# Moving the next element's pieces to other steps in the two cross-attention blocks with 64-dim heads

## What was changed

The plan, the steps of VectorE and `out_step` change; no instruction is added or left out. In L2_ca the second part of the keys and the first part of the queries come a step earlier and the last values go from step 6 to step 11, behind the key transposes. In L3_ca the context halves, queries, keys and transposes take other steps, cnorm goes from step 2 to step 1, the key rotation from steps 9 to 12 to steps 10 to 12, the last values behind the key transposes at step 15, and the output projection from step 5 to step 6. As the order of the pieces differs, some of them land in the other bank.

```diff
     "L2_ca": dict(
-        plan={0: ["CT0", "CT1"], 1: ["XT", "KP0"], 2: ["KP1"], 3: ["QP0"], 4: ["QP1"], 5: ["V0"], 6: ["V1"],
-              8: ["QT0"], 9: ["QT1", "KT1"], 10: ["KT0"]},
+        plan={0: ["CT0", "CT1"], 1: ["XT", "KP0", "KP1"], 2: ["QP0"], 4: ["QP1"], 5: ["V0"],
+              8: ["QT0"], 9: ["QT1", "KT1"], 10: ["KT0"], 11: ["V1"]},
         dve={0: ["norm"], 3: ["ksq"], 4: ["kss"], 5: ["qsq"], 6: ["qss", "rsq"], 7: ["qsc", "ksc"]},
         pool={},
         out_step=3, lag=2, s_banks=4, t_banks=2, w_banks=[7, 5], out_bank=7),
...
     "L3_ca": dict(
-        plan={1: ["XT"], 2: ["QP0"], 3: ["QP1"], 4: ["CT0"], 6: ["CT1"], 7: ["KP0"], 8: ["KP1"], 9: ["V0"],
-              10: ["V1"], 11: ["QT0"], 12: ["QT1"], 13: ["KT0"], 14: ["KT1"]},
-        dve={0: ["norm"], 2: ["cnorm"], 9: ["kr0"], 10: ["kr1"], 11: ["kr2"], 12: ["kr3"]},
+        plan={2: ["XT"], 3: ["CT0"], 4: ["QP0"], 5: ["QP1"], 7: ["CT1"], 9: ["KP0", "KP1"], 10: ["V0"], 13: ["QT0", "QT1"],
+              14: ["KT0", "KT1"], 15: ["V1"]},
+        dve={0: ["norm"], 1: ["cnorm"], 10: ["kr0"], 11: ["kr1"], 12: ["kr2", "kr3"]},
         pool={4: ["qr0"], 5: ["qr1"], 6: ["qr2"], 7: ["qr3"], 8: ["qr4"], 9: ["qr5"]},
-        out_step=5, lag=4, s_banks=3, t_banks=2, w_banks=[7, 3], out_bank=7),
+        out_step=6, lag=4, s_banks=3, t_banks=2, w_banks=[7, 3], out_bank=7),
```

## What the kernel has to compute

```python
x = _rmsnorm(latents, s1)
q, k, v = x @ wq_c, inputs @ wk_c, inputs @ wv_c      # as einsums, by head
q, k = (_qk_norm(q), _qk_norm(k))
logits = jnp.einsum('bqhd,bkhd->bhqk', q, k) * scale  # k, v repeated 4 times over the heads
latents = latents + (softmax(logits) @ v) @ wo_c
```

```python
h = _rmsnorm(hidden_states, ln1_w)
kv = _rmsnorm(kv_states, ln1_w)
q, k, v = h @ Wq, kv @ Wk, kv @ Wv
q = _apply_rope(q, cos_q, sin_q)
k = _apply_rope(k, cos_k, sin_k)
scores = jnp.einsum('bhqd,bhkd->bhqk', q, k) / math.sqrt(HD)
probs = jax.nn.softmax(scores + attention_mask)
hidden = residual + (probs @ v) @ Wo
```

## Where the time went without the edit

| | |
|---|---|
| time, median of 3 | 1979.64 us (1979.53 to 1983.88) |
| profiled execution | 1980.68 us, span 1978.9 us |
| TensorE matmul busy | 1754.9 us, 89% |
| VectorE / ScalarE / GpSimd busy | 1303.2 / 853.5 / 705.1 us |
| L2_ca, 1118 to 1146 us: TensorE busy | 27.02 of 28 us |
| L3_ca, 1719 to 1754 us: TensorE busy | 32.40 of 35 us |
| L3_ca, from one norm of an element's rows to the next | 1683.03, 1719.97, 1756.94 us |

### One profiled run, no edit

The page is one execution under the profiler, slowest core; times in us unless marked ns, Lnnn a source line. Parts: engine busy times, 40 slices in busy tenths (PEclk is TensorE's granted clock), DMA queues, the critical chain, the costliest instruction groups (busy, mean ns, idle before and its releaser), DMA issues.

```text
span 1978.9 us, 35132 instructions
## 1 busy us (share of the span) xinstructions
PE 1754.9 (89%) x11058; PEld 1238.7 (63%) x11058; DVE 1303.2 (66%) x3302; ACT 853.5 (43%) x2497; POOL 705.1 (36%) x796
## 2 busy tenths in 40 slices
PE   5979998889997879988899999997988989999998
PEld 4756665679976667555674544684445855555567
DVE  5867667411137877888665556896778966657665
ACT  3645554333335633665334344342332445445431
POOL 2325555220022334776423333330001335545543
PEclk9989999789998989999999999998999999999999
DMA  4100000388861001002100020101001000000200
GB/s 172 37 26 13 12 8 16 115 294 325 319 223 64 0 1 32 33 31 74 69 12 13 16 71 0 54 1 64 0 0 50 27 1 13 23 11 11 75 1 19
DMA packets 37005, 115.13 MB, mean 58 GB/s; under 512 B 3344, under 2 KB 23728, under 8 KB 29728
## 3 DMA queue, kind: packets, MB, share of 16 engines
q1 hardware_dynamic: 34352, 107.33, 15.3%
q0 software_dynamic: 2544, 6.43, 1.0%
HBM read 99.34 MB, written 14.40 MB: 57 GB/s over the span
## 4 chain that ended last, share of the span: by engine, by line
PE 42%; DVE 19%; issue 18%; POOL 13%; ACT 5%; DMA 2%; POOLq 0%; DVEq 0%; SPq 0%; ACTq 0%
POOL arena L2062 10%; PE ps L1044 7%; PE ps L1084 4%; PE ps L1194 4%; PE ps L1206 4%; PE ps L849 3%; PE ps L977 2%; PE ps L955 2%; PE ps L844 2%; PE ps L922 2%; PE ps L889 1%; ACT arena L1322 1%; PE ps L829 1%; PE ps L894 1%; DVE rstd L1518 1%
## 5 line engine op out<-in xcount | busy, mean ns | idle before, releaser
L2062 POOL TENSOR_TENSOR arena<-arena,rinv 112x375 f32<-112x375 f32 (+1 forms) x448 | 370.9, 829 | 469.5 <-DVE rinv L1727 458.7
L922 PEld LDWEIGHTS ps<-cst,arena 112*125 112x125 f32 (+1 forms) x1408 | 185.4, 181 | 167.9 <-issue 81.9
L922 PE MATMUL ps<-cst,arena 112*125 112x112 f32 (+1 forms) x1408 | 243.9, 291 | 38.6 <-POOL arena L2062 35.5
L1322 ACT ACTIVATE arena<-ps,negmax 112x375 f32<-112x375 f32 (+1 forms) x384 | 190.6, 502 | 159.9 <-DVE negmax L1722 159.6
L1736 DVE COPY arena<-ps 125x336 f32<-125x336 f32 x384 | 190.5, 497 | 41.7 <-PE ps L922 40.3
L1722 DVE TENSOR_REDUCE negmax<-ps 112x1 f32<-112x375 f32 (+1 forms) x288 | 158.2, 549 | 69.3 <-PE ps L894 61.4
L1322 ACT ACTIVATE arena<-arena,negmax 112x112 f32<-112x112 f32 (+1 forms) x256 | 125.5, 491 | 137.8 <-DVE negmax L1711 92.5
L1044 PE MATMUL ps<-h_split_sb,w_split_sb 128*128 128x448 f32 x768 | 171.9, 371 | 7.7 <-POOL w_split_sb L2138 2.9
L844 PE MATMUL ps<-wat,arena 128*125 128x256 f32 (+1 forms) x608 | 153.5, 390 | 8.9 <-ACT arena L1266 7.5
L1044 PEld LDWEIGHTS ps<-h_split_sb,w_split_sb 128*128 128x128 f32 x768 | 145.1, 191 | 23.7 <-POOL w_split_sb L2138 4.9
L844 PEld LDWEIGHTS ps<-wat,arena 128*125 128x125 f32 (+1 forms) x608 | 108.9, 188 | 43.2 <-issue 20.2
(11 more groups left out here) (225 smaller groups left out, 3254.0 us busy)
## 6 DMA issues: line engine op xcount, KB each, us to landing
wml<-in_wm_L_moe SPq DMA_DIRECT2D x21, 1028.0 KB, 7.7
wml<-in_wm_L_moe SPq DMA_DIRECT2D x21, 1024.0 KB, 8.3
craw<-in_ctx SPq DMA_DIRECT2D x32, 375.0 KB
wml<-in_wm_L_m SPq DMA_DIRECT2D x3, 3072.0 KB, 13.9
wat<-in_wa_L_ca SPq DMA_DIRECT2D x2, 2560.0 KB, 10.0
wml<-in_wm_L_m SPq DMA_DIRECT2D x2, 2048.0 KB, 9.5
keys_hbm<-arena SPq DMA_DIRECT2D x8, 375.0 KB
arena<-keys_hbm SPq DMA_DIRECT2D x8, 375.0 KB
```

What stands on the lines that cost most here:

```text
L922: last = nc.tensor.transpose(ps[0:blk.kp, T_BANK + s % blk.t_banks, o:o + S], buf[:, i * blk.nk + q * blk.kp:i * blk.nk + (q + 1) * blk.kp ...
L1322: last = go(probs[0:S, s % blk.nprobs, i * nk:(i + 1) * nk], src[:, i * nk:(i + 1) * nk], ACT.Exp, scale=-1.0 if blk.mask == "input" else ...
L2062: pool.tensor_tensor(p3, p3, r3, ALU.mult).then_inc(scaled, 1)
```

## Forecast, written ahead of the run

TensorE was taken to set the pace, with gaps, in both cross blocks with 64 dims. L3_ca's loop at 13 us and L2_ca with both starts at about -2 us were given as +10 us: 1989 us, range 1972 to 1998.

## Measured

Change in run time: +0.88%.

The changed kernel takes 2001.84 us (median of four, 1997.6 to 2002.88) against 1981.76 us before (four, 1979.53 to 1985.66), so the medians lie 20 us apart. The ratio is 1.0088, 95% interval 1.0046 to 1.0129, which is about 17 us slower (9 to 26). Its profiled execution took 1997.6 us, with a span of 1995.8 us.

What follows compares the result with a forecast made beforehand.

Steps and rivals of the forecast that it cites:

- the longer start of the blocks: Start of L2_ca and L3_ca: longer, but counted with L2_ca's trade of waits into about -2 us in all.
- the sum for the loop of L3_ca: L3_ca's loop: 3.9 - 1.5 - 1.7 + 1.5 = 2.2 us slower an element, 13 us for six elements behind a transfer.
- the waits for the second context half and the rotated queries would go: L3_ca on TensorE: steps put between these pairs remove both waits, 0.9 + 0.8 us an element.
- cnorm at step 1 would hit the transfer harder: L3_ca: VectorE's context norm, moved from step 2, stops earlier for the late context and holds step 2's maxima behind it.
- 3.9 us of work out of the shadow less 1.5 us of work moved in: L3_ca: two query projections leave the transfer's time, about 3.9 us; first context half and last values enter, about 1.5 us.
- the key rotation a step later would cost 1.5 us an element: L3_ca on VectorE: first part, 2.2 us, falls between step 10's scores and the last maximum; 1.5 us estimated lost.
- the two waits traded for one at the query transposes: L2_ca: waits before output projection and scores gained, as much lost at query transposes; about -2 us with both blocks' starts.

## Afterwards

### Why the prediction was wrong

The forecast was slower, 1989 us in a range of 1972 to 1998 us; measured were 2001.84 us, 20 us above the kernel before where 9 were forecast. The direction held. Two steps failed above all: the longer start of the blocks got no price of its own and was counted into a gain of 2 us, and the sum for the loop of L3_ca had no term for TensorE's clock.

**The main cause.** In L3_ca, cnorm (VectorE's norm of the context) stands a step earlier and the transposes of the first context half stand directly behind it, but the context it reads still lands 6 us after the last maximum of the element before. TensorE waits there for 1.3 us on average (6.6 us over five elements, the longest 1.8 us), its clock falls to 1.2 GHz, for some 3 us in three of the five and almost 7 us in two, and an element takes 39.2 us in place of 36.95 us. With the context issued about one element earlier and nothing else moved, an element took 35.9 us at full clock and the kernel 1985.15 us, the same as before the change (ratio 1.0000, 0.9981 to 1.0020). From the first scores of L3_ca to the last it was 270.9 us then, against 288.7 us in the changed kernel and 277.7 us before: in the loop the late transfer cost all that was lost, and what the order gains besides.

**The step that failed most: that the longer start of both blocks fits into L2_ca's gain, about -2 us together.** The start of L3_ca alone, up to its first scores, grew from 18.3 to 26.6 us, +8.2 us. The first element's pieces follow the order of the plan, and that order now has the context ahead of the queries, while cnorm for the first element comes behind all the residual updates on VectorE: 5.90 us of waiting and then eight projections at half clock (5.89 us in place of 3.69 us). With 22 matmuls that nobody reads in that wait, and the context issued early, the start took 24.2 us, so at least 2.4 us are the clock. The rest, at most 5.8 us, is the order: the start's mean granted clock was 0.95 with these matmuls, above the 0.91 of before (0.78 in the changed kernel), and TensorE has two more waits of 1.7 us in it, for the rotated queries and the rotated keys. The start had been argued without looking at its rows.

**That the waits for the second context half and the rotated queries would go: right.** Both are gone from the loop's waits, as is that for the turned keys. They were put at 1.7 us an element; with the late transfer out of the way the new order is 1.1 us an element faster than the undisturbed elements of before (35.9 against 36.95 us).

**That cnorm at step 1 would hit the transfer harder, because the query projections no longer fill its time: right as a mechanism, wrong in its terms.** It was priced as 3.9 us of work out of the shadow less 1.5 us of work moved in. The changed kernel with 7 matmuls that nobody reads put into the wait had the transfer as late and the clock at 1.00, and its elements took 37.0 us. So the wait costs at most 1.1 us an element (37.0 against 35.9 us). The other 2.2 us (39.2 against 37.0 us) are the half clock, a term that the sum did not have at all, although the trace of before had one element of 39.94 us at a clock of 0.91 beside four of 36.95 us at 1.00. The Trainium skill, "TensorE: Matmul & The Clock Gate", section "HAM oscillation — how this bites in real kernels", describes such a loop: a matmul kernel whose TensorE waits for a transfer in every tile and starts each tile at the low clock. The trace here agrees, with a fall in every element after the change. The waits that it shows for that kernel are about 3 to 5 us long; here the fall came with waits of 1.2 to 1.8 us, and the measurement decides.

**That the key rotation a step later would cost 1.5 us an element: not borne out.** With the transfer early, TensorE had no wait for the rotation in the loop, and the score matmuls stood at most 0.3 us an element longer for the maxima. The rotation itself was shorter too: its first part took 594 ns an instruction, in place of the 782 ns that the price rests on.

**L3_ca's loop, 2.2 us an element and 13 us forecast:** 39.2 against 36.95 us is 2.2 us too, and from the first scores to the last it was 11.0 us (277.7 to 288.7 us), against a trace of before that had lost 3 us to one fall of the clock. That is luck and not a confirmation. The measured 2.2 us are 1.1 us gained by the order, at most 1.1 us of wait and 2.2 us of half clock. In the forecast, work out of the shadow at 2.4 us and a rotation at 1.5 us stood where the clock was missing.

**L2_ca:** forecast a small gain, the two waits traded for one at the query transposes. The trade is as forecast (7.5 us gone, 7.5 us added). In the trace of the changed kernel the block was 1.1 us shorter; changed alone it made the kernel 1.0025 times as long (1.0004 to 1.0047), about 5 us, with the clock at 0.97 in the block. One wait of up to 1.5 us an element replaces several of at most 0.8 us, and the clock falls behind some of them.

The forecast's own parts, +13 and -2 us, add up to 11 and not to the 10 us given, which changes nothing here. The sum by the profiled executions, +11.0 in L3_ca's loop, +8.2 in its start and -1.1 in L2_ca, is 18.1 us; their spans differ by 16.9 us, as the blocks that did not change differ by some us in either direction. The rest to the 20 us of the medians is not in a trace, and the ratio's interval of 9 to 26 us leaves open whether there is one. L2_ca's clock, which varied from trace to trace, is one place for it; that is argued, not shown.

### What to carry to other kernels

A wait's price on TensorE is its length and what the clock does afterwards: several waits below a microsecond at full clock can be cheaper than one of 1.2 us that takes their sum's place. So before moving work that fills a wait, look for the release time of what stands behind it, here a transfer whose issue waited, together with that of the mask, for the last maximum, which only the mask needs; free that first. The short waits are not safe either: the kernel before had a fall of the clock in one of five elements of L3_ca, and the same schedule in another trace in two of five. And where a plan also sets the order of the first element, read the start as a case of its own.

### What the runs showed of the hardware

- In the loop of L3_ca, in all five elements looked at, one idle stretch of 1.2 to 1.8 us on TensorE, behind busy rows at full clock, was followed by 1.2 GHz, from its end or up to 1.4 us later. It stayed there some 3 us in three elements and almost 7 us in two, though TensorE was busy all that time.
- Matmuls that nobody reads, put into the wait, held the clock at 1.00 in every element. Each 128-column one of this type took 0.23 us, as two instructions (28 took 3.30 us); with 14 in the wait in place of 7, an element took 38.5 us in place of 37.0 us.
- The first part of the key rotation on VectorE took 782 ns an instruction before and 594 ns after, for the same shape, and the second 581 and 283 ns. In both, an instruction of GpSimd's query rotation ran beside it; what made the difference was not isolated.
- The same L2_ca took 216.5 to 222.9 us in seven traces, with a mean granted clock from 0.99 down to 0.96.
